# Sums of scaled state copies by adding DMA transfers in place of GpSimd additions

## What was changed

State 0's sum stays an addition on GpSimd (it also takes in `y_next`), with a semaphore of its own, `first_c`. For states 1 to 14, GpSimd issues a DMA transfer from `ytmp` to `yside` that adds on arrival. `added_c` now counts 16 for each transfer, and each transfer waits until the one before has landed. GpSimd's stage puts the sum of state n - 2 ahead of the product for state n + 2, where it was behind it. The waits of ScalarE and VectorE follow.

```diff
+def added(b, n):
+
+    return 16 * (b * (SCALES - 1) + n)
...
-        scaled_c, added_c = sem("scaled_c"), sem("added_c")
+        scaled_c, first_c, added_c = sem("scaled_c"), sem("first_c"), sem("added_c")
...
                 if n == 0:
 
                     wait(pool, read_out, i * READS)
+                    g.tensor_tensor(yside[:], y_next[:, 1:4, :], ytmp[:, n % 2], ALU.add).then_inc(first_c, 1)
                 else:
-                    wait(pool, added_c, scaled(i, n) - 1)
-                g.tensor_tensor(yside[:], y_next[:, 1:4, :] if n == 0 else yside[:], ytmp[:, n % 2],
-                                ALU.add).then_inc(added_c, 1)
+
+                    if n == 1:
+                        wait(pool, first_c, i + 1)
+                    wait(pool, added_c, added(i, n - 1))
+                    g.dma_start(yside[:], ytmp[:, n % 2], accum_op=ALU.add).then_inc(added_c, 16)
...
+                        if n - 2 in OFF:
+                            add_c(i, n - 2)
                         if n + 2 < NS:
                             b_times_u(i, n + 2, u)
-                        if n - 2 in OFF:
-                            add_c(i, n - 2)
...
-                wait(act, added_c, i * SCALES + max(n - 1, 0))
+                if n == 2:
+                    wait(act, first_c, i + 1)
+                elif n > 2:
+                    wait(act, added_c, added(i, n - 2))
+                else:
+                    wait(act, added_c, added(i, 0))
...
                 if n == NS - 1:
 
-                    dve.wait_ge(added_c, (i + 1) * SCALES)
+                    dve.wait_ge(added_c, added(i + 1, 0))
```

## The computation

```
A_bar = jnp.exp(dt_t[:, :, None] * A)
h = A_bar * h + dt_t[:, :, None] * B_t[:, None, :] * x_t[:, :, None]
y_t = jnp.einsum('bdn,bn->bd', h, C_t)      # sum over the 16 states n
...
return y + x * D_param
```

## Baseline

| what | value |
| --- | --- |
| median of 3 runs | 1539.49 us |
| the profiled execution | 1545.29 us, its span 1543.5 us |
| TensorE matmul busy | 1290.5 us (84%) |
| VectorE busy | 1275.5 us (83%) |
| GpSimd busy | 1295.3 us (84%) |
| ScalarE busy | 895.4 us (58%) |
| chain that ended last | PE 33%, DVE 25%, issue 14%, ACT 11%, POOL 10%, DMA 6% |
| DMA packets | 75093, 159.03 MB, mean 103 GB/s |

### Its profile

One profiled execution on the slowest core, in us unless ns is written; L12 is line 12 of the kernel. 1 busy time (PEld: TensorE's weight loads), 2 busy tenths in 40 slices (PEclk: granted clock), 3 DMA queues, 4 the chain that ended last, 5 costly groups with the idle time before them and its releaser, 6 DMA issues.

```text
span 1543.5 us, 29771 instructions
## 1 busy us (share of the span) xinstructions
PE 1290.5 (84%) x10740; PEld 1116.3 (72%) x10740; DVE 1275.5 (83%) x2807; ACT 895.4 (58%) x1918; POOL 1295.3 (84%) x638
## 2 busy tenths in 40 slices
PE   2454969889897988889898988989798988989996
PEld 1334857868786877878787786868687787878884
DVE  3867997989898898989899898989899898989540
ACT  2666666575656657565665747566665757564211
POOL 2999978999989899989989898998999899987022
PEclk9956979999999999999999999999999999999997
DMA  4231303325161413416160332516151331512132
GB/s 159 96 151 42 152 29 108 100 103 148 42 207 42 145 64 139 111 50 200 42 200 27 140 91 93 156 42 207 42 152 57 144 106 65 171 42 57 43 83 69
DMA packets 75093, 159.03 MB, mean 103 GB/s; under 512 B 7425, under 2 KB 57794, under 8 KB 66498
## 3 DMA queue, kind: packets, MB, share of 16 engines
q1 hardware_dynamic: 74946, 157.12, 31.8%
HBM read 113.58 MB, written 9.44 MB: 80 GB/s over the span
## 4 chain that ended last, share of the span: by engine, by line
PE 33%; DVE 25%; issue 14%; ACT 11%; POOL 10%; DMA 6%; SPq 1%; DVEq 0%; ACTq 0%; POOLq 0%
PE mb L1112 17%; DVE h L865 11%; PE hT L1099 5%; POOL yside L479 5%; DMA late<-rw_rows 4%; DVE acc L909 3%; ACT ytmp L586 3%; PE mb L1131 3%; PE mb L1121 3%; POOL mixT L491 3%; POOL v L468 2%; DMA rw_rows<-rwT 2%; DVE y L889 1%; ACT norm L692 1%; PE mb L1228 1%
## 5 line engine op out<-in xcount | busy, mean ns | idle before, releaser
L865 DVE TENSOR_TENSOR_SCAN h<-abar,v 128x512 f32<-128x512 f32 x512 | 620.0, 1212 | 10.3 <-POOL v L468 8.7
L1112 PE MATMUL mb<-whi,xhi 128*128 128x192 f16 x2048 | 514.7, 251 | 95.2 <-ACT acc L633 36.5
L572 ACT ACTIVATE abar<-dt,negA 128x512 f32<-128x512 f32 x480 | 333.8, 696 | 390.4 <-DVE h L865 386.7
L468 POOL TENSOR_TENSOR v<-u,bb 128x1024 f32<-128x1024 f32 x224 | 528.1, 2362 | 4.7 <-DMA u<-u_next 4.4
L1112 PE MATMUL mb<-whi,xlo 128*128 128x192 f16 x2048 | 514.6, 251 | 0.0
L1112 PE MATMUL mb<-wlo,xhi 128*128 128x192 f16 x2048 | 514.4, 251 | 0.0
L479 POOL TENSOR_TENSOR yside<-yside,ytmp 128x768 f32<-128x768 f32 x224 | 413.4, 1845 | 104.6 <-ACT ytmp L586 103.1
L909 DVE SCALAR_TENSOR_TENSOR acc<-mb,rws,acc 128x192 f32<-128x192 f32 x896 | 313.4, 407 | 86.9 <-PE mb L1112 86.6
L1099 PE MATMUL hT<-ident,h 128*128 128x128 f32 x2048 | 296.3, 293 | 102.6 <-ACT ytmp L586 49.1
L1099 PEld LDWEIGHTS hT<-ident,h 128*128 128x128 f32 x2048 | 249.3, 152 | 132.7 <-DVE h L865 98.6
L1112 PEld LDWEIGHTS mb<-whi,xhi 128*128 128x128 f16 x2048 | 204.7, 100 | 107.2 <-ACT acc L633 40.2
(11 more groups left out here) (134 smaller groups left out, 1265.7 us busy)
## 6 DMA issues: line engine op xcount, KB each, us to landing
bb<-b_rows SPq DMA_DIRECT2D x64, 1024.0 KB, 8.5
late<-rw_rows SPq DMA_DIRECT2D x64, 512.0 KB, 7.6
xt<-x_dram SPq DMA_DIRECT2D x16, 512.0 KB, 5.8
dt<-dt_next SPq DMA_DIRECT2D x16, 512.0 KB, 6.8
u<-u_next SPq DMA_DIRECT2D x16, 512.0 KB, 7.5
late<-x2a SPq DMA_DIRECT2D x16, 512.0 KB, 2.9
late<-late SPq DMA_DIRECT2D x16, 512.0 KB, 3.8
out_dram<-outt SPq DMA_DIRECT2D x16, 512.0 KB, 2.9
```

Source lines behind the costliest of these rows:

```text
L468: g.tensor_tensor(v[:, n % 4], src[:], bb[:, n, :].unsqueeze(1).broadcast_to([P, CH, L]), ALU.mult).then_inc(v_done, 1)
L572: a.activation(abar[half][:], src[:, half, :], ACT.Exp, scale=negA[:, half, n:n + 1]).then_inc(abar_done, 1)
L865: w.tensor_tensor_scan(h[:, n % 2, half, :], abar[half][:], v[:, n % 4, half, :], 0.0, ALU.mult, ALU.add).then_inc(scan_done, 1)
L1112: ins = m.matmul(dst, s[:, xs, c, t * P:(t + 1) * P], wt[:, c, e * QKV:(e + 1) * QKV], start=j == 0, stop=j == len(parts) - 1)
```

## A guess before measuring

The prediction took no single engine as the bound and latency of the serial sums as what counts. From 1539 us, plus 43 (sequence ends), plus 25 (spreads), minus 16 (GpSimd's relief) gave 1591; it predicted 1590 us, range 1515 to 1690.

## Timing with the edit

New time over old: 1.1791, so slower.

The change makes the kernel 18% slower: 1817.3 us (median of 4 runs, 1804.7 to 1825.7) against 1540.2 us for the kernel before, ratio 1.1791 with a 95% interval of 1.1719 to 1.1862. That is 277 us, or 17.3 us for each of 16 sequences. The forecast was 1590 us, with a range of 1515 to 1690.

A forecast was written before the change was run, and what follows sets the result against it.

The forecast's parts named there:

- no single engine bounds the kernel: Whole kernel: TensorE, VectorE and GpSimd each 83 to 84% busy, the chain of waits handing over between TensorE, VectorE and ScalarE.
- the 16 us of the forecast: GpSimd, relieved of some 12 us per sequence, perhaps 1 us on a path that matters: about 16 us returned in all.
- latency decides: Chain of sums: what counts is how late each transfer lands, because each sum must wait for the one before.
- The estimate of 4.5 us for a landing: Adding transfer of 384 KB: near 2.6 us as a copy, 4.5 us with the addition's second read and software issuing.
- The budget of 5.7 us a sum: Chain of sums: 224 additions in place start between 54.2 and 1419.3 us, so one sum may take about 5.7 us.
- Lateness beside spreads: Sums beside the 1 MB spreads of 8.5 us: landings at times pass 5.7 us, adding an estimated 25 us.
- The end of a sequence: Last sum before VectorE's closing read-outs, the tightest place: a landing 2.7 us later, 16 times, costs 43 us.
- GpSimd's next product comes late: GpSimd's in-order work: when a landing passes 5.7 us, its wait also delays its next product; no separate size given.
- The counter case: Sums land within 3 us, read-outs lose 1 us, products and head mixing gain 3 us per sequence: 1507 us; faster 0.23.

## Review

### Why the prediction was wrong

A sum here is the addition of state n's scaled copies into `yside`, and a transfer's landing is the time from its issue until its data is in place. A spread is a transfer that copies rows to all partitions: 1 MB for four rows of B, 512 KB for a part of the routing weights.

The main cause: the sums of states 9 and 11, and at times that of state 12, are issued while the spreads of B, the next input, the spreads of the routing weights and the moves of `dt` and `u` are under way, and there an adding transfer of 384 KB lands after 9 to 13 us, where the median is 4.1. Each sum has to wait for the one before, so everything behind it is late by that much. With only sums 9 to 12 by transfers the kernel took 1749.7 us, 205 us above the kernel before (1545.1); with only sums 1 to 8 it took 1579.7 us, 33 us above. With all sums by transfers, but both kinds of spreads cut to an eighth and a quarter of their partitions, it took 1645.1 us, 114 us above the kernel before with the same cut.

What the prediction said, step by step:

- Right: no single engine bounds the kernel. GpSimd became 198 us lighter, an issue took 0.9 us of it where 1 us was guessed, and the kernel was slower all the same. Whether this relief gave back the 16 us of the forecast is not shown: every run that takes additions from GpSimd also has landings.
- Right: latency decides. The estimate of 4.5 us for a landing was near the median of 4.1 us. (Of the two transfers that it was read from, the one of 32 KB is a store to the chip's DRAM and no copy inside the on-chip memory; it hardly weighs in the estimate.) The budget of 5.7 us a sum is a mean, though, and hides the places that matter: from sum 11 to sum 12 the kernel before took 3.6 us, less than any of these transfers took to land (3.9 us at the least).
- **The step that failed** is "Lateness beside spreads adds an estimated 25 us". It is the right mechanism, mis-sized by a factor of about six: when both kinds of spreads were cut, the loss fell from 277 to 114 us, by 163 us, and sums 9 to 12 alone cost 205 us. No working stands behind the 25 us. The estimate took the meetings for something that happens at times, a little over budget. They are fixed by the schedule: three of the four spreads of B and the next input go out as soon as the next B is stored, at about sum 9, and the routing weights follow at about sum 11, in every sequence that has them. In one sequence of the trace sums 9, 11 and 12 landed after 12.3, 9.4 and 10.6 us. The excess over 4.1 us is 20 us there, close to the 17.4 us that this sequence lost behind sum 9.
- Also missing was a term for the sums of states 1 to 8, which meet few other transfers: 33 us with these alone by transfers.
- The end of a sequence, 16 landings 2.7 us later or 43 us, was about right in the full change: its last sum landed after 4.2 us on the mean, in place of 1.8 us of addition, and on top of sums 9 to 12 the sums 13 and 14 added 33 us (1784.6 against 1749.7 us, each against its own kernel before). With only sums 13 and 14 by transfers the kernel took 1636.0 us, 91 us above, since sum 13 was then issued right behind the moves of `dt` and `u` and landed after 8.4 us on the mean. So a transfer's price depends on when the sums ahead of it end.
- That GpSimd's next product comes late was not felt: VectorE waited 8.4 us for products, before 8.7.
- The counter case, sums landing within 3 us, did not occur: the shortest landing was 3.9 us.

Who pays is seen in VectorE's waits (us, times, longest), the kernel before first:

```profile
DVE acc L909 <- PE mb L1112: 86.6, 132, 3.0
DVE y L889 <- PE hT L1099: 17.1, 27, 3.0
```

```profile
DVE acc L922 <- PE mb L1125: 147.3, 220, 4.4
DVE y L902 <- PE hT L1112: 83.4, 43, 7.5
```

The way on from a late sum is the buffer: `ytmp` has two, so ScalarE's copies for state n + 2 wait for sum n (291.8 us in all, 11.5 before). Until they are made, TensorE can't turn the next state into `hT`, and its projections stand behind that turn in order: in one sequence the copies started at 827.51 after a wait of 5.10 us, and the next turn at 828.81. So VectorE waited 66 us longer for `hT` and 61 us longer for projections, and 97 us longer for the last sum (106.5 against 9.5); for the decay, which ScalarE makes behind the copies, only 21 us longer (21.9 against 1.2). Together that is 245 of the 277 us. How much of the 61 us is due to TensorE's lower granted clock (0.877 against 0.949) no run separates.

The Trainium skill, "DMA: Bandwidth & Descriptors", section "Issuing engines are not separate DMA queues", states that transfers started by ScalarE, SyncE or GpSimd run on the same 16 DMA engines and interleave with each other. The trace agrees: the sums came on a queue of their own, issued by GpSimd, and still the 1 MB spreads went from 8.5 to 12.2 us at the median, and sums beside other transfers landed after as much as 13.4 us, with a median of 4.1 over all sums.

The same page, in "Anatomy of one DMA — SWDGE (gpsimd) path", fits 2.0 us plus bytes / 436e3 to a transfer issued by GpSimd, from which 2.9 us would be an estimate for 384 KB. Here an adding one never landed under 3.9 us, so the measurement decides; whether the addition makes the difference was not tried.

Open is what else makes the 33 us of sums 1 to 8. The change puts GpSimd's sum ahead of its product, and this order alone, without a transfer, took 7 us (1554.3 against 1546.9). Open too is how the 114 us that stay with small spreads divide into plain latency and the meetings that are left.

### What to carry to other kernels

Price a DMA transfer on a serial chain by its landing at the moment in which it is issued, not by its median: lay the issue times of all other transfers beside it, since a periodic schedule makes the two meet in every round. Taking 198 us of work off an engine that waits for others anyway gave no gain here, and a step that follows its predecessor directly was better done by an engine in 1.8 us than by a transfer in 4 us. Where some steps of a chain must move to DMA, take those that fall into the part of the round with few other transfers; even so the eight sums there made this kernel 2% slower (1579.7 against 1546.4 us). And measure the parts together as well as apart: a late step shifts those behind it, which may bring them into a meeting or out of one.

### What the runs showed of the hardware

- An adding transfer of 384 KB within the chip's memory landed after 3.9 us at the least, and its packets took 2.1 us of each DMA engine, where those of the kernel's other transfers took 1.3 us for as many bytes. The DMA engines' busy share rose from 32 to 55%, in a longer run, with 55% more bytes.
- A small transfer is held up as well: the 32 KB store of the routing weights landed after 9.4 us at the median in place of 4.2.
- The lateness is not in proportion to the bytes beside a sum: with 3.5 MB issued around it (three spreads and the input) a sum landed after 11.2 us, with 0.88 MB (the input and three cut spreads) after 8.3 us. How the engines share themselves out between the queues stays open.
- TensorE's mean granted clock fell from 0.949 (0.927 to 0.952 in other runs of the kernel before) to 0.877 of full speed, so more of the time was at the 1.2 GHz level, while TensorE's matmul busy share fell from 84 to 76%; its 128x192 matmul went from 251 to 263 ns on the mean. In one sequence the clock was between 0.77 and 0.92 from 822 to 877 us, around the late sums, where TensorE was busy for 39.9 of 55 us; from 877 to 933 us it was 1.00, the 2.4 GHz level, throughout.
